# Edges and flags of the second attention layer worked out for four heads at a time on VectorE

### Which function is being tuned?

```python
topk = max(1, int(Tx * 0.3))
scale = Dx ** (-0.5)
...
scores = jnp.einsum('bhid,bhjd->bhij', q, k) * scale
topk_scores, indices = jax.lax.top_k(scores, topk)
...
masked = masked.at[bi, hi, ti, indices].set(topk_scores)
attn = jax.nn.softmax(masked, axis=-1)
out = jnp.einsum('bhij,bhjd->bhid', attn, v)
```

### What does the change do?

Per quad of four heads, VectorE now picks the four edges in one comparison, one multiplication and one reduction of 4 x 16 values, in the slot where the fourth head's list is done, and writes 4 x 22 flag signals with two more comparisons; the lists of candidates and of the best are kept for 8 heads. The three small steps of each head (`hits`, `matched`, `open_end`) are gone, and so are ScalarE's two flag activations per quad. GpSimd writes one column of the signals, and computes the cuts ahead of `near` in a slot instead of behind it. TensorE sums the signals in one matmul with 88 columns. VectorE's order within a slot differs by the slot's place in the quad: the wait for `near` stands behind the first sorting steps, and three copies of one value are put into each quad.

```diff
...
+        hits, picked = sb("hits", [P, 4, WINDOW]), sb("picked", [P, 4, WINDOW])
+        FAR, CLEAN = WINDOW + SEGS, WINDOW + SEGS + 1
+        VIEWS = CLEAN + 1
+        signals = sb("signals", [P, H, VIEWS])
...
-        FL = OT[0:1, 192:196]
+        FL = OT[0:1, P:P + 4 * VIEWS]
...
                     pe.wait_ge(bad_s, q + 1)
+                    pe.wait_ge(far_s, q + 1)
                     if not (isinstance(it, int) and q == 0):
-                        pe.wait_ge(flag_v, q)
-                    pe.matmul(FL, k.ones[:, 0:1], twice[:, h0:h0 + 4], start=True, stop=False)
-                    pe.matmul(FL, k.ones[:, 0:1], hidden[:, h0:h0 + 4], start=False, stop=True).then_inc(flag_p, 1)
+                        pe.wait_ge(checked, q)
+                    pe.matmul(FL, k.ones[:, 0:1], signals[:, h0:h0 + 4, :].rearrange("p j c -> p (j c)"), start=True, stop=True).then_inc(flag_p, 1)
...
-                if lagged(it, h, FLAG, H, TOTAL) is not None and ends(h, FLAG):
-
-                    q, h0 = quad(it, h, FLAG), (h - FLAG - 3) % H
-                    act.wait_ge(same_s, nth(it, h, FLAG) + 1)
-                    act.activation(twice[:, h0:h0 + 4], same[:, h0:h0 + 4], ACT.Square, bias=less1[:, :])
-                    act.wait_ge(gap_s, q + 1)
-                    act.activation(hidden[:, h0:h0 + 4], gap[:, h0:h0 + 4], ACT.Sign).then_inc(bad_s, 1)
...
-            CUTL = HIT - C2
+            CUTL = HIT
...
+                if lagged(it, h, CUTL, H, TOTAL) is not None and ends(h, CUTL):
+                    h0, q = (h - CUTL - 3) % H, quad(it, h, CUTL)
+                    four = slice(h0, h0 + 4)
+                    pool.wait_ge(edge_s, q + 1)
+                    pool.tensor_tensor(cut[:, four].bitcast(I32), side[:, four].bitcast(I32), edge[:, four].bitcast(I32),
+                                       ALU.subtract).then_inc(cut0_s, 1)
+                    pool.tensor_scalar(signals[:, four, FAR], rank[:, four], float((2 * WINDOW - 1) ** 2) - MISS ** 2, 2.0,
+                                       ALU.is_gt, ALU.mult).then_inc(far_s, 1)
+                    pool.wait_ge(cut0_s, q + 1)
+                    pool.tensor_tensor(cut_steep[:, four], cut[:, four], steep[:, :].broadcast_to([P, 4]), ALU.mult).then_inc(cut_s, 1)
...
-                if has3 is not None:
-                    dve.wait_ge(top_s, l3 + 1)
-                if has2 is not None:
-                    dve.wait_ge(near_s, l2 + 1)
...
-                if has4 is not None:
-                    dve.wait_ge(rank_s, l4 + 1)
-                    dve.wait_ge(sort_s, SORTS * l4 + SORTS)
-                    dve.scalar_tensor_tensor(hits[:, :], odd2[:, :], rank[:, one4], best[:, h4 % 2, :], ALU.is_equal, ALU.mult,
-                                             accum_out=edge[:, one4]).then_inc(edge_s, 1)
...
-                    dve.tensor_scalar(matched[:, :], best[:, h4 % 2, :], edge[:, one4], None, ALU.is_equal, ALU.add,
-                                      accum_out=same[:, one4]).then_inc(same_s, 1)
...
-                    dve.tensor_reduce(open_end[:, one3], mine.rearrange("p (g r) -> p g r", r=8)[:, :, 7], AX, ALU.max)
...
+                def past_waits(c):
+                    dve.tensor_copy(idle[:, 2 * h + c:2 * h + c + 1], half[0:1, :])
+
+                if h % 4 == 0:
+                    if check:
+                        dve.wait_ge(flag_p, qp + 1)
+                        dve.tensor_scalar(seen[:, :], FL, 1.0, None, ALU.mult, ALU.add, accum_out=flag_sum[:, :]).then_inc(flag_v, 1)
+                    sort_first()
+                    first_sorted()
+                    if check:
+                        dve.wait_ge(flag_v, qp + 1)
+                    past_waits(0)
+                    sort_rest()
+                    if check:
+
+                        total = dve.value_load(flag_sum[0:1, 0:1].bitcast(I32), min_val=0, max_val=2 ** 31 - 1)
+                        with dve.If(total > 0):
+                            dve.tensor_reduce(flags[:, :], FL.rearrange("p (j c) -> p j c", c=VIEWS), AX, ALU.add)
+                            dve.drain()
+                            with dve.Fori(0, 4) as j:
+                                general(j, hp, qp)
+                        dve.nop().then_inc(checked, 1)
+                    rest_made()
+                    near_made()
+                    past_waits(1)
+                    top(0)
+                    sort_last()
+                    top(1)
+                    top(2)
+                    top(3)
+                elif h % 2:
+                    if chain:
+                        dve.wait_ge(rank_s, l4 + 1)
+                        dve.wait_ge(sort_s, SORTS * l4 + SORTS)
+                        dve.tensor_tensor(hits[:, :, :], odd2[:, :].rearrange("p (o r) -> p o r", o=1).broadcast_to([P, 4, WINDOW]),
+                                          wide(rank[:, four], WINDOW), ALU.is_equal).then_inc(choice_s, 1)
+                        sort_first()
+                        first_sorted()
+                        dve.wait_ge(choice_s, 2 * q4 + 1)
+                        dve.tensor_tensor(picked[:, :, :], hits[:, :, :], best[:, ring4, :], ALU.mult).then_inc(choice_s, 1)
+                        sort_rest()
+                        dve.wait_ge(choice_s, 2 * q4 + 2)
+                        dve.tensor_reduce(edge[:, four], picked[:, :, :], AX, ALU.add).then_inc(edge_s, 1)
+                    else:
+                        sort_first()
+                        first_sorted()
+                    near_made()
+                    if picks:
+                        dve.wait_ge(cut_s, qp + 1)
+                        if not (isinstance(it, int) and lp < MASKS):
+                            dve.wait_ge(turned, lp - (MASKS - 1))
+                        dve.tensor_scalar(mask[:, hp % MASKS, :], z[:, hp % RING, :], cut[:, onep], AWAY,
+                                          ALU.is_lt, ALU.mult).then_inc(mask_s, 1)
+                    if not chain:
+                        sort_rest()
+                    top(0)
+                    rest_made()
+                    if chain:
+                        past_waits(0)
+                    if lagged(it, h, TOPL, H, TOTAL) is not None and ends(h, TOPL):
+                        q, ring = quad(it, h, TOPL), ((h - TOPL) // 4) % 2
+                        dve.wait_ge(part_s, PART_STEPS * q + PART_STEPS)
+                        if not (isinstance(it, int) and q < 2):
+                            dve.wait_ge(top_in, 16 * 4 * (q - 1))
+                        dve.transpose(flip[:, ring, :], parts[:, ring, :]).then_inc(flip_s, 1)
+                    top(1)
+                    sort_last()
+                    top(2)
+                    if chain:
+                        open_ends = cand[:, ring4, :].rearrange("p j (g r) -> p j g r", r=8)[:, :, :, 7]
+                        dve.wait_ge(edge_s, q4 + 1)
+                        dve.tensor_tensor(signals[:, four, WINDOW:FAR], open_ends, wide(edge[:, four], SEGS), ALU.is_gt)
+                        dve.tensor_tensor(signals[:, four, 0:WINDOW], best[:, ring4, :], wide(edge[:, four], WINDOW),
+                                          ALU.is_equal).then_inc(bad_s, 1)
+                    top(3)
+                else:
+                    sort_first()
+                    first_sorted()
+                    if norm:
+                        q = quad(it, h, NL)
+                        dve.wait_ge(ot, q + 2)
+                        dve.reciprocal(rden[:, hn:hn + 4], heads[:, :, HD]).then_inc(rd, 1)
+                    sort_rest()
+                    rest_made()
+                    near_made()
+                    if norm:
+                        dve.wait_ge(rd, q + 1)
+                        dst = ctx_all.rearrange("p t (g c) -> p (t g) c", g=QD)[:, bass.ds(q, 1), :].rearrange("p o (j d) -> p (o j) d", d=HD)
+                        dve.tensor_tensor(dst, heads[:, :, 0:HD], wide(rden[:, hn:hn + 4], HD), ALU.mult).then_inc(normed, 1)
+                    sort_last()
+                    top(0)
+                    top(1)
+                    top(2)
+                    top(3)
```

More of the change, by code:

```diff
@@ L947, in attention1 @@
         miss2 = sb("miss2", [P, 1])
-        tiny, less1 = sb("tiny", [P, 1]), sb("less1", [P, 1])
-        cand = sb("cand", [P, 2, 8 * SEGS])
+        tiny = sb("tiny", [P, 1])
+        cand = sb("cand", [P, RING, 8 * SEGS])
         rest = sb("rest", [P, 8 * SEGS])
[L951 to L954, removed]
+        best = sb("best", [P, RING, WINDOW])
+        hits, picked = sb("hits", [P, 4, WINDOW]), sb("picked", [P, 4, WINDOW])
+        edge, cut = sb("edge", [P, H]), sb("cut", [P, H])
+        FAR, CLEAN = WINDOW + SEGS, WINDOW + SEGS + 1
+        VIEWS = CLEAN + 1
+        signals = sb("signals", [P, H, VIEWS])
         odd2 = sb("odd2", [P, WINDOW])
-        flags, flag_sum = sb("flags", [1, 4]), sb("flag_sum", [1, 1])
```

(82 more changed lines are left out.)

### Where does the old version spend its time?

The page is one execution under the profiler, slowest core; times in us unless marked ns, Lnnn a source line. Parts: engine busy times, 40 slices in busy tenths (PEclk is TensorE's granted clock), DMA queues, the critical chain, the costliest instruction groups (busy, mean ns, idle before and its releaser), DMA issues. The chain is left out here.

```text
span 4009.8 us, 93044 instructions
## 1 busy us (share of the span) xinstructions
PE 2731.8 (68%) x25318; PEld 1636.3 (41%) x25318; DVE 2881.5 (72%) x10864; ACT 2582.6 (64%) x4340; POOL 1755.7 (44%) x4286
## 2 busy tenths in 40 slices
PE   3588888848736566655565666666665666665999
PEld 2133333325524344433343444444443444453665
DVE  6677777630263888887887888888887888864444
ACT  2155555523311889977787988898998999862222
POOL 3000000020011777765575776777776777752000
PEclk9599999968966677777676777778877877776999
DMA  3323223100012100001100001000001000000000
GB/s 113 39 30 39 33 34 39 19 4 24 18 43 56 25 8 4 7 4 23 17 4 4 7 4 28 13 4 7 4 12 29 7 4 6 5 1 27 6 8 8
DMA packets 131770, 77.04 MB, mean 19 GB/s; under 512 B 73287, under 2 KB 116055, under 8 KB 131463
## 3 DMA queue, kind: packets, MB, share of 16 engines
q1 hardware_dynamic: 131463, 74.32, 10.3%
HBM read 52.15 MB, written 19.14 MB: 18 GB/s over the span
## 5 line engine op out<-in xcount | busy, mean ns | idle before, releaser
L1127 PE MATMUL a_ST<-a_qs,a_ks 75*128 (+1 forms) x4096 | 678.6, 255 | 687.6 <-ACT a_eT L1171 675.9
L1227 POOL TENSOR_TENSOR a_near<-a_side,a_z 128x1024 int32<-128x1024 int32 x512 | 968.3, 1891 | 47.9 <-POOL a_side L1223 10.3
L1127 PEld LDWEIGHTS a_ST<-a_qs,a_ks 75*128 75x128 bf16 x4096 | 478.7, 118 | 815.3 <-issue 801.7
L1345 DVE TENSOR_SCALAR_CACHE_REDUCE a_z<-a_S,a_thr 128x1024 f32<-128x1024 f32 x512 | 650.9, 1271 | 82.5 <-issue 62.6
L1149 ACT ACTIVATE a_signs<-a_z,a_tiny 128x1024 bf16<-128x1024 f32 x512 | 587.5, 1147 | 99.1 <-DVE a_z L1345 86.2
L1142 ACT ACTIVATE a_signs<-a_S,search 128x1024 bf16<-128x1024 f32 x512 | 568.3, 1110 | 48.7 <-PE a_S L1079 48.7
L706 ACT ACTIVATE a_eT<-a_ST 128x512 f32<-128x512 f32 (+3 forms) x768 | 359.7, 490 | 368.9 <-PE a_ST L659 257.4
L1171 ACT ACTIVATE a_eT<-a_ST 128x1024 f32<-128x1024 f32 x512 | 516.2, 1008 | 9.5 <-PE a_ST L1128 9.5
L773 DVE TENSOR_REDUCE a_mx<-a_S 128x1 f32<-128x512 f32 (+3 forms) x768 | 387.7, 535 | 163.9 <-PE a_S L643 116.6
L1079 PE MATMUL a_S<-a_ks,a_qs 72*128 72x512 bf16 x1024 | 396.8, 477 | 129.9 <-DVE a_z L1345 73.7
L1164 ACT ACTIVATE a_mask<-a_z,a_cut_steep 128x1024 bf16<-128x1024 f32 x256 | 292.0, 1141 | 159.2 <-issue 126.6
(11 more groups left out here) (331 smaller groups left out, 5841.8 us busy)
## 6 DMA issues: line engine op xcount, KB each, us to landing
a_ks<-k_parts SPq DMA_DIRECT2D x288, 64.0 KB
a_qs<-q_parts SPq DMA_DIRECT2D x144, 64.0 KB
a_qs<-q_parts SPq DMA_DIRECT2D x288, 32.0 KB
a_qs<-a_flip SPq DMA_DIRECT2D x512, 0.8 KB
q_parts<-p_qp SPq DMA_DIRECT2D x48, 128.0 KB, 1.7
k_parts<-p_kp SPq DMA_DIRECT2D x48, 128.0 KB, 1.8
f_w<-L_ffn_W SPq DMA_DIRECT2D x16, 256.0 KB, 2.5
v_ones<-p_vst SPq DMA_DIRECT2D x8, 288.0 KB, 2.4
```

The costliest lines, as they stand in the source:

```text
L1127: pe.matmul(ST[:, block_of], ks[:, hl * SEQ + kb * P:hl * SEQ + (kb + 1) * P], qa, start=True, stop=False)
L1227: pool.tensor_tensor(near[:, hl % 2, :].bitcast(I32), side[:, one].bitcast(I32).broadcast_to([P, SEQ]), z[:, hl % RING, :].bitcast(I32), A ...
L1345: dve.tensor_scalar(z[:, h1 % RING, :], S[h1 % 2][:, :], thr1[:, one1], None, ALU.add, ALU.max, accum_out=zmax[:, one1]).then_inc(z_s, 1)
```

### How fast was the old version?

| | before |
|---|---|
| median of 3 runs, us | 4006.72 |
| lowest to highest, us | 4006.63 to 4008.45 |
| the profiled execution, its time, us | 4011.69 |
| its span, us | 4009.8 |
| mean granted TensorE clock, share of full | 0.791 |
| VectorE busy, us (share of the span) | 2881.5 (72%) |
| ScalarE busy | 2582.6 (64%) |
| TensorE busy | 2731.8 (68%) |
| GpSimd busy | 1755.7 (44%) |

### What happened to the run time?

Slower: a run takes 2.7% more time than it did.

The changed kernel takes 4113.81 us (median of 4 runs, 4109.61 to 4121.66) against 4007.59 us of the kernel before on the same chip. The ratio is 1.0266, with a 95% interval of 1.0248 to 1.0284: slower by 106 us, where 107 us less was forecast.

What follows compares the result with a forecast made beforehand. VectorE was taken to set the pace, ScalarE being the next limit. About 0.2 us less work and 0.7 us less waiting per quad gave 115 us; with a little taken off, 3900 us was forecast, range 3845 to 3960.

Steps and rivals of the forecast that it cites:

- 0.9 us less per quad: Layer 1's attention on VectorE: net about 0.2 us less work and 0.7 us less waiting per quad, 115 us in all.
- VectorE sets the pace of a quad of four slots: Layer 1's attention: VectorE paces each quad, 16.92 us with little idle, some 2,166 us over 128 quads.
- The waiting for `near`: VectorE's waits before `hits` and the flags, 0.82 us per quad; sorting ahead of the wait should fill most of it.
- Twelve per-head steps go: VectorE drops twelve per-head steps per quad, at an estimated mean of 0.12 us: 1.4 us saved.
- Five steps over four heads: New VectorE steps per quad replacing the per-head ones, estimated at 0.15 us each, 0.75 us together.
- Three copies, a wider flag read and newly exposed results of the sort: Added VectorE cost per quad of some 0.5 us, the copies being tiny.
- the branch on the flag sum: VectorE's 25.5 us wait before `rest` in 500 us, 0.88 us per quad, was to stay.
- The prediction's own way to a slower kernel: VectorE semaphore waits in the four-head chain, late flag sum, delayed `near`: 0.3 us more per quad, 4045 us; slower overall 0.12.
- ScalarE as the next limit: ScalarE, busy 453 of 500 us, near 15.5 us per quad, allows a 16.0 us quad but not much less.

### Why was the prediction wrong: a wait in every slot that the sum left out?

The forecast was 3900 us, from 0.9 us less per quad (four slots, each one head of one tile of queries); the kernel ended at 4113.81, with 0.5 us more in an ordinary quad. The main cause of the slowdown is one wait. The change makes VectorE wait for the end of its own last search in GpSimd's tile `near` ahead of `z`, its large step on the scores, in every slot, where it used to wait behind `z`. With that wait put back behind `z` (at the price of two tiny copies per quad), and the rest of the change kept, the kernel took 3944.83 us, 0.9853 of the kernel before timed beside it, where the whole change took 1.0266 of the kernel before. The same move alone in the kernel before cost 44 us.

- **VectorE sets the pace of a quad of four slots: right.** Moving waits and steps on VectorE alone took the time from 2.7% above to 2.1% below the kernel before.
- **The waiting for `near`, 0.82 us per quad, is filled by sorting: right, and a little small.** By the timelines 0.54 and 0.49 us stood in two slots of a quad, and both are gone.
- **Twelve per-head steps go, 1.4 us per quad: right** (1.42 measured from start to start). **Five steps over four heads cost 0.75 us: right** where nothing holds them up (0.62).
- **Three copies, a wider flag read and newly exposed results of the sort cost 0.5 us: too low by more than half.** They cost 1.24: the copies and the read 0.20, the step behind the first sort starts 0.55 later over the four slots, the product for `ctx` behind the second sort step 0.23, and the branch on the flag sum, which was to stay as it was, stands 0.26 longer.
- **The step that failed is the sum itself: it had no term for the wait ahead of `z`**, though the diff shows the move. It holds `z` back by 0.23 to 0.32 us per slot, 1.08 us per quad, 138 us in all. The prediction's own way to a slower kernel named semaphore waits, but other ones: the four-head chain shows only 0.2 us per quad of them, the flag sum was waited for once in 500 us (3.6 us), and the waits for `near` are gone.
- **Also missing: the step that writes the flag signals can meet GpSimd's step that writes `near`.** In 40 of 128 quads it took 1.70 to 1.84 us instead of 0.15, 63 us in all. Writing the signals two searches earlier in the slot removed every one of them and brought the time to 1.0131 of the kernel before.
- **Also missing, on the good side: the slow path ran once instead of three times**, some 36 us. No run shows why fewer quads are flagged; the old flag took the sign of a difference, the new one asks for strictly greater, so equal values are treated differently.
- **ScalarE as the next limit was not reached in the changed kernel.** Its waiting for `z` grew from 18.8 to 80.9 us in 500. With the wait behind `z` again ScalarE comes into view: in one slot of four `z` starts 0.03 us after ScalarE's `mask` ends, for which it waits, and 0.17 of the 1.08 us do not come back.

The terms close the account. Per quad, 1.08 for the wait, 1.24 for copies, exposed results and branch and 0.62 for the new steps, less 1.42 of old steps and 1.03 of waiting for `near`, make 0.49 us, 63 us in 128 quads. With 63 for the clash, 36 less for the slow path and 16 more at the ends of the 32 tiles (0.5 us each) that is 106 us, as measured; each term is good to a few us, so that it comes out to the microsecond is luck. With the wait behind `z` and the signals earlier the kernel took 3918.87 us, 0.9787 of the kernel before. That is close to the 0.973 that the forecast meant, but by luck: an ordinary quad is only 0.3 us shorter there, not the 0.9 of the forecast, and the slow path, which the forecast did not count, brings some 36 of the 82 us.

On the clash, the Trainium skill says on its page "SBUF — State Buffer", section "Who interferes with whom", that a VectorE instruction with two inputs in SBUF contends with a GpSimd instruction that reads SBUF, and that the port pair they share is an exclusive lock. The trace agrees: either the flag step took 1.70 to 1.84 us (40 quads) or `near` took 2.11 us or so instead of 1.89 (87 quads), never both in one quad. In the kernel before, the multiplication for `ctx`, which reads one input from PSUM and one from SBUF, started and ended within a `near` 124 times of 128 and lost nothing: it took at most 0.18 us there. (The x124 in the line below counts operand forms.)

```profile
...
L1407 DVE TENSOR_TENSOR ctx<-a_OT,a_rden x128: 167/172/192, 1375.5 to 3594.6; 128x32 f32 x124, 128x32 f32<-128x32 f32 x4
...
```

What stays open: the quad at the end of a tile is about 1.4 us longer than the others before, 1.9 with the change and 1.1 with the wait put back. That part of the gain of putting the wait back, some 26 us, is measured and not explained.

### What carries over to other kernels?

When a diff reorders waits on an in-order engine, price each one by what stands directly ahead of it: a wait for the engine's own last instruction exposes the end of that instruction, and in 512 slots 0.27 us becomes 138 us. Work taken off such an engine shows only if the waits between the remaining steps don't grow by as much, so add up the distances from start to start for a whole period, waits and all. Before a per-head step with a scalar operand becomes one wide step with two SBUF inputs, look at what GpSimd reads at that moment.

### What did the runs show of the hardware?

A wait for an instruction just issued on the same engine isn't free on VectorE: from the start of a search to the start of the next step it was 0.33 us without such a wait, and 0.54 to 0.68 us with it, while the search itself is recorded with 0.41 us. The Trainium skill's page "VectorE: DVE Perf Modes", section "The DRAIN you can't avoid", reports that a semaphore behind each of eight copies cost nothing extra. Here, where the next step waits for the semaphore, it did cost time, and the measurement decides: neighbours that don't wait overlap by some 0.08 us, and that overlap and 0.15 to 0.27 us more are lost with the wait.

The clash can turn on a very small difference: in two quads of the changed kernel the flag step starts at the same recorded distance behind the start of `near`, 0.08 us. In one of them `near` takes 2.11 us and the flag step 0.15, in the other 1.89 and 1.84. Where the recorded distance was 0.22 us, in 31 quads, the flag step was always the one held up. Overlapping the very end of a `near` cost nothing: with the wait put back behind `z`, the comparison `hits`, also with two inputs in SBUF, started 0.13 to 0.14 us before the end of a `near` in 124 quads and took its usual 0.22 us.
